# Opening of a two-layer model on one core: hidden bias on TensorE, GELU from PSUM, second product summed in place, fewer VectorE links per small layer

**Profiler page.** How to read it: one execution, slowest core, us unless ns; L and a number is a source line. 1 busy time by engine, 2 the same in 40 slices (tenths; PEclk the granted TensorE clock), 3 DMA queues, 4 the chain that set the end, 5 groups by cost and what they waited for, 6 DMA issues and landing times. The chain is left out here.

```text
span 2089.9 us, 32789 instructions
## 1 busy us (share of the span) xinstructions
PE 1806.2 (86%) x11504; PEld 1443.7 (69%) x11504; DVE 1366.5 (65%) x2036; ACT 1064.5 (51%) x1807; POOL 824.0 (39%) x825
## 2 busy tenths in 40 slices
PE   5688998998998989989989987298887989898997
PEld 3367777777877777777777866276665667676765
DVE  6567877777787777777778752377764555545553
ACT  4366656666566566566566562111105645545453
POOL 4115444544454444454355454110002434434341
PEclk7799999999999999999999997689997999999999
DMA  4112232322332322332232222500001000000000
GB/s 133 41 31 82 71 86 83 67 79 82 69 84 74 82 66 81 77 77 78 75 76 72 72 70 53 193 0 1 0 1 37 1 1 11 2 11 1 11 1 11
DMA packets 175882, 112.10 MB, mean 54 GB/s; under 512 B 8788, under 2 KB 172408, under 8 KB 175480
## 3 DMA queue, kind: packets, MB, share of 16 engines
q1 hardware_dynamic: 174952, 108.56, 19.1%
q10 hardware_dynamic: 784, 1.47, 0.2%
HBM read 107.12 MB, written 2.88 MB: 53 GB/s over the span
## 5 line engine op out<-in xcount | busy, mean ns | idle before, releaser
L745 DVE SCALAR_TENSOR_TENSOR conv<-piece,w,conv 128x1022 f32<-128x1022 f32 (+2 forms) x480 | 612.1, 1278 | 151.2 <-ACT conv L582 140.2
L77 PE MATMUL piece<-xnT_hi,w_hi 128*128 128x512 f32 x768 | 326.9, 426 | 29.5 <-DVE conv L745 17.9
L79 PE MATMUL piece<-xnT_hi,w_lo 128*128 128x512 f32 x768 | 307.5, 400 | 0.0
L78 PE MATMUL piece<-xnT_lo,w_hi 128*128 128x512 f32 x768 | 306.8, 400 | 0.0
L2043 DVE TENSOR_REDUCE at_nm<-at_S 128x1 f32<-128x128 f32 (+3 forms) x256 | 119.5, 486 | 196.1 <-PE at_S L1835 195.5
L1039 POOL TENSOR_TENSOR rn<-r 128x128 f32<-128x128 f32 x64 | 25.7, 401 | 517.5 <-ACT r L602 517.5
L582 ACT ACTIVATE conv<-piece,w 128x1024 f32<-128x1024 f32 x160 | 177.6, 1110 | 89.3 <-PE piece L79 89.3
L593 ACT ACTIVATE conv<-conv 128x1024 f32<-128x1024 f32 x160 | 169.4, 1058 | 104.2 <-DVE conv L745 103.5
L1963 ACT ACTIVATE at_P<-at_S,at_nm 128x128 f32<-128x128 f32 (+3 forms) x256 | 136.1, 532 | 163.3 <-DVE at_nm L2043 162.5
L77 PEld LDWEIGHTS piece<-xnT_hi,w_hi 128*128 128x128 f32 x768 | 149.3, 194 | 67.1 <-issue 25.1
L79 PEld LDWEIGHTS piece<-xnT_hi,w_lo 128*128 128x128 f32 x768 | 148.2, 193 | 34.1
(11 more groups left out here) (277 smaller groups left out, 3998.4 us busy)
## 6 DMA issues: line engine op xcount, KB each, us to landing
L<-cs_rows SPq DMA_DIRECT2D x64, 512.0 KB, 5.1
ecs<-ecs_rows SPq DMA_DIRECT2D x48, 512.0 KB, 5.6
rsB<-rs_rows SPq DMA_DIRECT2D x128, 128.0 KB, 3.0
w<-in_w_pack SPq DMA_DIRECT2D x16, 778.0 KB, 4.9
conv<-in_x SPq DMA_DIRECT2D x8, 512.0 KB, 6.1
wo<-in_w_out SPq DMA_DIRECT2D x8, 256.0 KB, 2.8
mi_ew<-in_expert_w SPq DMA_DIRECT2D x1, 2048.0 KB
conv<-in_woT SPq DMA_DIRECT2D x1, 2048.0 KB, 16.5
```

The costliest lines, as they stand in the source:

```text
L77: pe.matmul(out, w[0], x[0], start=first, stop=False)
L78: pe.matmul(out, w[0], x[1], start=False, stop=False)
L79: return pe.matmul(out, w[1], x[0], start=False, stop=last)
L745: dve.scalar_tensor_tensor(dst, piece[slot][:, :, 0:T - k], tap_w(u, ch, TAPS - 1 - k), dst, ALU.mult, ALU.add)\
```

**Timings so far.**

| what | value |
|---|---|
| time, median of 3 | 2079.1 us |
| profiled execution, its own time | 2091.7 us |
| its span | 2089.9 us |
| TensorE, VectorE, ScalarE, GpSimd busy over the span | 86%, 65%, 51%, 39% |
| granted TensorE clock, mean over the span | 0.945 |
| first product of the loop over head pairs (L341) | 128.0 us from the span's start |
| VectorE busy 40 to 60, 60 to 80, 80 to 100, 100 to 120 us | 14.2, 11.9, 14.3, 11.6 us |
| TensorE busy in the same stretches | 15.6, 12.4, 9.6, 16.1 us |

**Reference program.**

```python
x_norm = layer_norm(x, in_gamma, in_beta)                    # x: (4, 512, 256)
thought = x_norm[:, -1, :] @ agg_w + agg_b                   # (4, 256)
for _ in range(4):                                           # K_STEPS
    t = layer_norm(thought, pn_gamma, pn_beta)
    t = gelu(t @ d1_w + d1_b)                                # (4, 1024)
    thought = thought + (t @ d2_w + d2_b)                    # (4, 256)
broadcast = (thought @ bc_w + bc_b)[:, None, :]
```

**Modification.** TensorE adds the hidden bias as a one-row product into the sum of d1, and ScalarE's GELU reads PSUM. The second product sums its eight parts into one PSUM area of four rows, so that the copy of the parts and the product that folds them are gone, with the selection matrix. VectorE has two links a layer left, the kept turn and the state, and the taps and half pieces are laid anew between the links. The token normalisation, the loads on ScalarE's queue, the split of the first weights and GpSimd's work are put in another order. The diff, without the declarations of a buffer and of the semaphores' names:

```diff
--- before.py
+++ after.py
...
@@ -182,8 +182,8 @@
         w_dt = place(S, 256, KD * H).rearrange("p (k h) -> p k h", k=KD)
         stats = place(S, 320, TILES * 6).rearrange("p (t x) -> p t x", t=TILES)
         mv = place(S, 416, TILES * 2).rearrange("p (t x) -> p t x", t=TILES)
-        hidden_bias, hidden = place(Sdl, 0, D), place(Sdl, D, D)
-        part = place(dtx2, 0, D)
+        hidden_bias = [place(dtx, 0, D)[0:1, :], place(dtx, D, D)[0:1, :], place(dtx2, 0, D)[0:1, :], place(Sdl, 0, D)[0:1, :]]
+        hidden = place(Sdl, D, D)
         hT = place(dtx2, D, D).rearrange("p (t x) -> p t x", t=2)
         xT = BT[0][:, 0, 0:KD * 32].rearrange("p (k x) -> p k x", k=KD)
         raw, ab, relu, tot, cs_rows, ecs_rows = (m.work[:, i * 512:(i + 1) * 512] for i in range(6))
@@ -479,11 +479,13 @@
             def th_up(n):
 
                 pe.wait_ge(s.th_T, n + 1)
-                pe.wait_ge(s.th_d1_loaded, 80)
+                pe.wait_ge(s.th_d1_loaded, 16 * 5)
+                pe.wait_ge(s.na_ones, 2)
                 for k in range(KD):
                     for j in range(4):
-                        mm = pe.matmul(right[j * 32:(j + 1) * 32, :], xT[:, k, :], f["d1"][:, k, j * D:(j + 1) * D],
-                                       start=(k == 0), stop=(k == KD - 1))
+                        pe.matmul(right[j * 32:(j + 1) * 32, :], xT[:, k, :], f["d1"][:, k, j * D:(j + 1) * D], start=(k == 0), stop=False)
+                for j in range(4):
+                    mm = pe.matmul(right[j * 32:(j + 1) * 32, :], ones[0:1, 0:32], hidden_bias[j], start=False, stop=True)
                 mm.then_inc(s.th_h_ready, 1)
 
             def th_turn_hidden(n):
@@ -495,17 +497,11 @@
             def th_down(n):
                 pe.wait_ge(s.th_hT, n)
                 pe.wait_ge(s.th_d2_loaded, 16)
-                for t in range(2):
-                    for j in range(4):
-                        mm = pe.matmul(right[j * 32:(j + 1) * 32, :], hT[:, t, j * 32:(j + 1) * 32], f["d2"][:, 2 * j + t, :],
-                                       start=(t == 0), stop=(t == 1))
-                mm.then_inc(s.th_part_ready, 1)
-
-            def th_fold(n):
-
-                pe.wait_ge(s.th_part, n)
-                pe.wait_ge(s.na_sel, B)
-                pe.matmul(left[0:B, :], f["sel"], part, start=True, stop=True).then_inc(s.th_row_ready, 1)
+                for j in range(4):
+                    for t in range(2):
+                        mm = pe.matmul(right[0:B, :], hT[:, t, j * 32:j * 32 + B], f["d2"][:, 2 * j + t, :],
+                                       start=(j + t == 0), stop=(j + t == 4))
+                mm.then_inc(s.th_row_ready, 1)
 
             def th_broadcast():
                 pe.wait_ge(s.th_T, K_STEPS + 2)
@@ -516,6 +512,10 @@
                                        start=(k == 0), stop=(k == KD - 1))
                 mm.then_inc(s.th_bc_ready, 1)
 
+            def halves(*numbers):
+                for n in numbers:
+                    half_piece(n)
+
             pe.wait_ge(s.na_ident, 16)
             th_turn(0)
             turn_tokens(0)
@@ -524,35 +524,38 @@
             th_turn(1)
             turn_tokens(2)
             th_up(1)
-            half_piece(0)
             turn_tokens(3)
+            halves(0)
             th_turn_hidden(1)
-            half_piece(1)
+            halves(1)
             steps()
             th_down(1)
-            half_piece(2)
-            th_fold(1)
-            half_piece(3)
+            halves(2, 3)
             turn_steps()
-            for n in range(2, K_STEPS + 1):
-                at = 4 + 5 * (n - 2)
+            th_turn(2)
+            halves(4)
+            sums()
+            halves(5)
+            th_up(2)
+            halves(6)
+            th_turn_hidden(2)
+            halves(7)
+            th_down(2)
+            halves(8, 9)
+            for n in range(3, K_STEPS + 1):
+                at = 10 + 6 * (n - 3)
                 th_turn(n)
-                half_piece(at)
-                if n == 2:
-                    sums()
+                halves(at, at + 1)
                 th_up(n)
-                half_piece(at + 1)
+                halves(at + 2)
                 th_turn_hidden(n)
-                half_piece(at + 2)
+                halves(at + 3)
                 th_down(n)
-                half_piece(at + 3)
-                th_fold(n)
-                half_piece(at + 4)
+                halves(at + 4, at + 5)
             th_turn(K_STEPS + 1)
-            half_piece(19)
+            halves(22)
             th_broadcast()
-            for n in range(20, 2 * NP):
-                half_piece(n)
+            halves(23)
             pe.wait_ge(s.na_csd, 1)
             pe.wait_ge(s.na_cs_kept, 1)
             pe.wait_ge(s.na_rows_kept, 1)
@@ -663,8 +666,10 @@
                 act.activation(m.xnT2[0][:, :, at], m.xnT[:, :, at], ACT.Copy).then_inc(s.na_xn_hi, 1)
 
             def gelu(n):
-                act.wait_ge(s.th_h_biased, n)
-                act.activation(hidden, hidden, ACT.Gelu).then_inc(s.th_gelu, 1)
+                act.wait_ge(s.th_h_ready, n)
+                act.activation(hidden, bank[3][:, D:2 * D], ACT.Gelu).then_inc(s.th_gelu, 1)
+
+            def keep_hidden(n):
                 act.wait_ge(s.th_h_turned, n)
                 act.activation(hT[:, :, :].rearrange("p t x -> p (t x)"), bank[3][:, 0:D], ACT.Copy).then_inc(s.th_hT, 1)
 
@@ -675,12 +680,19 @@
             def first_fin(i):
                 fin(0, i, i, i % 2, i // 2)
 
+            def row_in(i, v, sem):
+                act.dma_start(f["rows"][0:B, i, :], v.partition_broadcast(B)).then_inc(sem, 16)
+
+            row_in(0, io.in_gamma, s.th_in_loaded)
+            row_in(1, io.in_beta, s.th_in_loaded)
+            act.dma_start(f["agg"], io.agg_w.rearrange("(k p) n -> p k n", p=128)).then_inc(s.th_agg_loaded, 16)
+            row_in(2, io.agg_b, s.th_rows_loaded)
+            row_in(3, io.pn_gamma, s.th_rows_loaded)
+            row_in(4, io.pn_beta, s.th_rows_loaded)
+            row_in(5, io.d2_b, s.th_rows_loaded)
+            act.dma_start(f["d1"], io.d1_w.rearrange("(k p) n -> p k n", p=128)).then_inc(s.th_d1_loaded, 16)
             for j in range(4):
-                act.dma_start(hidden_bias[j * 32:(j + 1) * 32, :], io.d1_b[j * D:(j + 1) * D].partition_broadcast(32)).then_inc(s.th_d1_loaded, 16)
-            for i, v in enumerate((io.in_gamma, io.in_beta, io.agg_b, io.pn_gamma, io.pn_beta, io.d2_b)):
-                act.dma_start(f["rows"][0:B, i, :], v.partition_broadcast(B)).then_inc(s.th_rows_loaded, 16)
-            act.dma_start(f["agg"], io.agg_w.rearrange("(k p) n -> p k n", p=128)).then_inc(s.th_agg_loaded, 16)
-            act.dma_start(f["d1"], io.d1_w.rearrange("(k p) n -> p k n", p=128)).then_inc(s.th_d1_loaded, 16)
+                act.dma_start(hidden_bias[j], io.d1_b[None, j * D:(j + 1) * D]).then_inc(s.th_d1_loaded, 16)
             keep_tokens(0)
             keep_tokens(1)
             act.wait_ge(s.na_w0, 16)
@@ -688,6 +700,7 @@
             keep_tokens(2)
             gelu(1)
             keep_tokens(3)
+            keep_hidden(1)
             first_tap(0)
             act.preload_act_table_set("natural_log_exp_and_others")
             act.wait_ge(s.na_per_head, 16 * (B + 1))
@@ -700,8 +713,9 @@
             act.activation(ab, ab, ACT.Ln, bias=1.0).then_inc(s.na_ln, 1)
             first_tap(1)
             first_fin(0)
+            first_tap(2)
             gelu(2)
-            first_tap(2)
+            keep_hidden(2)
             act.preload_act_table_set("natural_log_exp_and_others")
             act.wait_ge(s.na_rows_kept, 1)
             act.activation(ecs_rows, cs_rows, ACT.Exp).then_inc(s.na_rows_exp, 1)
@@ -715,14 +729,15 @@
             first_fin(2)
             first_tap(4)
             first_fin(3)
+            first_tap(5)
             gelu(3)
-            first_tap(5)
-            first_fin(4)
-            first_tap(6)
-            first_fin(5)
-            first_tap(7)
+            keep_hidden(3)
+            for i in (4, 5, 6):
+                first_fin(i)
+                first_tap(i + 2)
             gelu(4)
-            for i in range(6, NP):
+            keep_hidden(4)
+            for i in range(7, NP):
                 first_fin(i)
                 if i + 2 < NP:
                     first_tap(i + 2)
@@ -873,18 +888,10 @@
                     dve.tensor_tensor(state, bank[3][0:B, D:2 * D], rows[0:B, 2, :], ALU.add).then_inc(s.th_state, 1)
                 else:
                     dve.wait_ge(s.th_biased, n)
-                    dve.tensor_tensor(state, bank[3][0:B, 0:D], biased, ALU.add).then_inc(s.th_state, 1)
+                    dve.tensor_tensor(state, bank[3][0:B, D:2 * D], biased, ALU.add).then_inc(s.th_state, 1)
                 dve.wait_ge(s.th_state, n + 1)
                 if n < K_STEPS:
                     th_moments(n + 2, state)
-
-            def th_hidden(n):
-                dve.wait_ge(s.th_h_ready, n)
```

(110 more changed lines are left out.)

**Effect.** New time over old: 1.0039, so close to no change.

The changed kernel takes 2088.0 us (median of 7, 2084.2 to 2093.3) against 2079.1 us for the kernel before (median of 7, 2069.7 to 2088.9): ratio 1.0039, 95% interval 1.002 to 1.0058, so 0.4% slower. I had forecast 2057 us, 1% faster.

A forecast was written before the change was run, and what follows sets the result against it. The prediction took the opening to be bound by VectorE stopping for links of small layers. Gains of 16 us (layers 2 to 4), 4 us (tail) and 2 us (front) make 22 us, giving 2057 us, 8 times in 10 between 2049 and 2070.

The forecast's parts named there:

- the loop behind it is unchanged and simply starts earlier: Loop over head pairs, behind the opening: no change in its own time, so the opening's 22 us reach the end.
- Bound of the opening: Before the loop over head pairs: no engine is full; VectorE, in order, stops for links of four small dependent layers.
- The size of the opening's gain: Whole opening before the loop over head pairs: 22 us less, from layers 2 to 4, the tail and the front.
- layers 2 to 4: Opening, state of layer 1 to that of layer 4: 72.7 us become 57 us, 16 us less.
- ahead of layer 1's state: Opening's front: step-size wait about 4 us shorter, rounded down to 2 us less for the reordered GpSimd work.
- behind layer 4's state: Opening's tail after layer 4: three taps fewer, 4 us less.
- 10 us of waits: Layers 2 to 4: VectorE waits still left, as TensorE's granted clock was only 0.74.
- the 47 us of the sum: Layers 2 to 4, VectorE's work: 46 us, minus six links of 0.42 us, plus three taps drawn forward (3.8 us).
- the wait for the step sizes: VectorE ahead of layer 1: shrinks by about 4 us from 8.6 us, by the earlier weight split and hidden bias off VectorE.
- the three taps drawn forward: VectorE's taps moved from behind layer 4 into layers 2 to 4: 3.8 us more there, 4 us less in the tail.
- The way to no gain that I named: Opening: TensorE stays at lower clock, products take twice as long, waits before the state 6 us or more a layer; about 2071 us.
- slower 0.02: Whole kernel: chance 0.02 of being slower, beside 0.87 for over 0.5% faster and 0.11 for within 0.5%.

**Why the prediction was wrong.**

The main cause: the change made TensorE's program 44 instructions longer ahead of the loop over head pairs, and at that place every jump back to the loop's head makes TensorE wait for its code. This costs about 20 us, more than the opening gained (14.6 us in the traces). Shown by runs: the kernel before with nothing but 44 idle instructions (waits that are already met) put in front took 2099.9 us (1.0099 of the kernel before), and the changed kernel with 95 idle instructions in front took 2070.5 us (0.9952). Compared at like places the change is a gain: where both kernels have their code in the bad place the changed one is 11.9 us faster (2088.0 against 2099.9 us), and with 95 idle instructions in front of both 11.3 us (2070.5 against 2081.8 us).

The median time less the loop's start in the kernel's one trace ("rest") parts the kernels by the waits at the loop's head and by nothing else that was varied:

| kernel, idle instructions in front | time | loop starts | rest | waits at the loop's head |
|---|---|---|---|---|
| before, none | 2079.1 us | 128.0 us | 1951 us | none |
| before, 95 | 2081.8 us | 128.2 us | 1954 us | none |
| changed, 95 | 2070.5 us | 116.2 us | 1954 us | none |
| changed, 212 | 2083.5 us | 126.4 us | 1957 us | none |
| before, 64 | 2099.7 us | 127.5 us | 1972 us | five |
| before, 44 | 2099.9 us | 126.3 us | 1974 us | five |
| changed, none | 2088.0 us | 113.4 us | 1975 us | five |

**The step that failed** was "the loop behind it is unchanged and simply starts earlier". Its instructions are unchanged; their place is not, and this cost, put at nothing, was about 20 us. From the loop's first product to the end the changed kernel took 1972.9 us, the kernel before 1961.9 and 1955.2 us in two traces, and the changed kernel with 95 idle instructions in front 1956.3 us. The waits seen directly are five of 1.5 to 1.8 us, together 8.6 us, inside a group of 16 products at the head of the loop, and one of 6.5 us (before: 3.5 us) behind a jump back in the attention's loop that follows:

```profile
PE at_Q L77 <- issue: 6.5, 1, 6.5
```

With the 95 idle instructions both are gone, 15 us of the 16.6 us by which the part behind the loop's start is shorter in the traces. The kernel before already paid 3.5 us of them. Against it, then, the new waits explain some 12 us of the 20.

A part of the other 8 us goes with TensorE's granted clock. The kernel before with 44 idle instructions had a median of 0.949 over the whole execution, the kernel before beside it 0.953; the changed kernel had 0.953, and with 95 in front 0.957. Over 17 executions of the kernel before, 0.01 of clock goes with about 14 us, so 0.004 is some 6 us, by estimate. At one place the traces show a wait and the lower clock together: from 6 to 16 us behind the jump in the attention's loop, where the wait of 6.5 us ends, TensorE was granted 0.76 on average in the changed kernel, and 1.00 with 95 in front, where nothing waits (length, PE, PEld, DVE, ACT, POOL busy, clock, DMA share, GB/s). That the waits also lowered the clock of the whole execution is not shown.

```profile
1816.50:1826.50 10.00, 8.51 (x44) 7.00 (x46) 4.87 (x11) 2.97 (x11) 2.31 (x2) 0.76 0.01 2
```

```profile
1811.60:1821.60 10.00, 9.44 (x62) 6.91 (x61) 4.33 (x10) 5.16 (x16) 4.51 (x4) 1.00 0.00 1
```

The attention's loop differs in more than its wait. Between 1800 and 1945 us the changed kernel and the kernel before each load ten packets of code, the kernels with 64, 95 or 212 idle instructions in front one or two. This is the changed kernel, then the one with 95 in front:

```profile
q8 instruction: 10, 0.16, 0.5%
```

```profile
q8 instruction: 1, 0.02, 0.0%
```

From that jump back to the next branch it takes 127.0 us and 119.3 us, and the kernel before takes 125.7. So idle instructions in front can also take away a cost that the kernel before pays; with 64 of them its time rose all the same. Why this loop's code stays in some places and not in others is not settled: with 212 idle instructions the code stands 256 instructions, by the count above one whole block, behind its old place, where the waits at the first loop's head are as before, and yet this reload is gone.

**Bound of the opening** (VectorE stopping for links of the small layers): right. Its waits for the bias and for the copied parts, 20.2 us together, are gone, and the clock that TensorE was granted from 60 to 80 us rose from 0.74 to 0.91 (from 80 to 100 us it was 0.83, before 0.88).

**The size of the opening's gain**: forecast 22 us, measured 14.6 us in the traces. By terms:

| term | forecast | measured |
|---|---|---|
| layers 2 to 4 | 72.7 to 57 us | 72.7 to 63.1 us |
| ahead of layer 1's state | 2 us less | 4.4 us less (43.6 to 39.2) |
| behind layer 4's state | 4 us less | 0.5 us less (11.7 to 11.2) |

In layers 2 to 4 I left 10 us of waits, and there are 14.6: 9.2 us before the state and 5.3 us before taps. The rest, 48.5 us of work, is near the 47 us of the sum. Summing the second product in place made it longer, which I had not priced at all. The two groups of 16 passes, before and after, at the same clock:

```profile
40.17 1.07 PE L500 MATMUL scan<-conv,dtx 128*32 128x256 f32 x16
```

```profile
35.49 3.62 PE L502 MATMUL scan<-conv,dtx 128*4 128x256 f32 x16
```

A single pass takes 379 ns in both. Written to four bands of 32 partitions they overlap and end in 1.07 us; written to the same four rows they follow each other every 0.22 us and take 3.62 us, 2.55 us more a layer, all of it between the last two links, where VectorE then waits 2.7 to 3.3 us. The weights are also narrower now (128x4 instead of 128x32), and no run parts the two.

Ahead of layer 1 the gain came, but not where it was looked for: the wait for the step sizes, forecast to shrink by 4 us, grew from 8.6 to 10.0 us. VectorE reached it at 25.7 instead of 31.8 us. In the kernel before it had waited 4.0 us for GpSimd until then, and after the reordering of GpSimd's work and of the token normalisation it did not wait for GpSimd at all. That the front gained more than forecast was luck.

Behind layer 4 the three taps drawn forward did not help, as the last pieces start only when the last taps have freed their PSUM (at 108.2 us TensorE has waited 2.9 us for a tap), and the broadcast product behind them is waited for, 3.7 us.

**The way to no gain that I named** (TensorE at its lower clock, waits gathering before the state, 2071 us) was not what happened. The waits before the state grew to 3 us, not 6, and not by the clock: all 64 passes of the second products took 379 or 380 ns. That products take twice as long at the lower clock was near what the kernel before shows: those of a half piece follow each other every 0.43 us from 62.9 to 64.6 us, where it was granted 0.50, and every 0.23 us from 68.2 to 68.6 us, where it was granted 1.00. The number was off as well: with 6 us a layer and nothing from the front my own terms give 2067 us, not 2071. I gave slower 0.02, with no rival in which code that is not touched becomes slower.

**Where the waits stand against the loads.** In the loop over head pairs the first packet behind the jump had landed when the loop's first products started (in the trip entered at 403.8 us: 405.6 and 407.5 us), and the wait came further in, as the next packet landed (408.9 us; TensorE went on at 410.3 us). With 44 and 212 instructions, 256 in all, the waits at the loop's head are as before the change.

**What to carry to other kernels.**

When an edit ahead of a loop changes how many instructions an engine runs, what is behind it can change its time with no instruction of its own changed: compare the span from the loop's first instruction to the end, not only the edited stretch, and look for waits without a cause inside a group of equal products just behind a jump. Compare two versions at like places of their code too, for instance with the same idle instructions in front of both, before their difference is put down to the change. A few idle instructions where the engine has nothing to do move the code (here 95 turned 0.4% slower into 0.5% faster, while 64 in front of the kernel before made it 0.8% slower), but count what they cost: about 108 ns each. How many are right was found here by trying, after a first count had the place wrong. And before products are merged into one PSUM area, see whether they overlapped on different bands, as 16 passes did here (1.07 us, and 3.62 us on the same four rows).

**What the runs showed of the hardware.**

- Behind each of the five jumps back of the loop over head pairs q8 starts to load a 16 KB packet 0.9 to 1.3 us after the jump and the next 3.9 to 5.1 us after it, in all eight traces, so at every place of the code tried here. The first product of L318 starts 3.5 to 4.1 us after the jump; ahead of it run the products of L308, until 3.4 to 3.9 us after the jump. Where TensorE then had to wait (the changed kernel, and the kernel before with 44 and with 64 instructions in front), it went on 6.3 to 7.4 us after the jump, 1.2 to 1.5 us after the second packet had landed. By the counts of recorded instructions above, so by estimate, a block that ends 34 instructions into the loop ran out (waits of 1.4 to 1.9 us), one that ends 14 in ran out sooner (2.2 to 2.9 us), and at 78 there was no wait.
- That loop loads its code again in every trip: from 400 to 550 us, about one trip, the changed kernel and then the same with 95 idle instructions in front show

```profile
q8 instruction: 10, 0.16, 0.4%
```

```profile
q8 instruction: 9, 0.15, 0.4%
```

  From one jump to the next 1989 to 1995 of TensorE's instructions are recorded.
- A wait that is already met costs TensorE about 108 ns when many follow one another: 212 of them, from 1.0 us on, end at 23.9 us.
